# The residual add after a layer norm: split between VectorE and GpSimd, or whole on VectorE

### What is the reference?

```python
def _layernorm(x, axis=-1, eps=1e-5):
    m = jnp.mean(x, axis=axis, keepdims=True)
    v = jnp.var(x, axis=axis, keepdims=True)
    return (x - m) / jnp.sqrt(v + eps)

# x: (8, 2048, 1024) float32
# attn(x): bound = circ_conv(x, bind_key)
#          hologram[t] = sum over s <= t of sigmoid(decay)**(t-s) * bound[s]
#          return x + gate * circ_corr(hologram, unbind_key)
# ffn(x):  h = silu(x @ wg.T) * (x @ wu.T)          # HIDDEN = 3072
#          return h @ wd.T                          # int weights / 127
x = x + _layernorm(attn(_layernorm(x)))
x = x + _layernorm(ffn(_layernorm(x)))
```

### What does the change do?

The residual add in `lnacc_s3`, which both the retrieval stage and the down projection call, becomes one VectorE instruction over all 1024 columns. The GpSimd instruction goes, and with it every wait on the GP semaphore. The function still returns a pair, with 0 in the second place.

```diff
@@ lnacc_s1
         if t_free_dv:
             w("scalar", "DV", t_free_dv[0])
-            w("scalar", "GP", t_free_dv[1])
@@ lnacc_s3
         w("vector", "SC", sc_nrm)
         w("vector", "DV", x_war_dv)
-        dv_xadd = op("vector", lambda e: e.tensor_tensor(
-            Xt[:, 0:512], Xt[:, 0:512], Tb[:, 0:512], ALU.add), "DV")
-        w("gpsimd", "SC", sc_nrm)
-        gp_xadd = op("gpsimd", lambda e: e.tensor_tensor(
-            Xt[:, 512:1024], Xt[:, 512:1024], Tb[:, 512:1024], ALU.add), "GP")
-        return sc_nrm, (dv_xadd, gp_xadd)
+        dv_xadd = op("vector", lambda e: e.tensor_tensor(Xt[:], Xt[:], Tb[:], ALU.add), "DV")
+        return sc_nrm, (dv_xadd, 0)
@@ between the retrieval stage and the feed-forward part
-    w("gpsimd", "GP", dv_xattn[15][1])
-    w("scalar", "GP", dv_xattn[15][1])
-    w("vector", "GP", dv_xattn[15][1])
@@ emit_ln2
             w("vector", "DV", dv_xattn[t][0])
-            w("vector", "GP", dv_xattn[t][1])
@@ dn_stage3
             w("sync", "DV", dv_xfin[t][0])
-            w("sync", "GP", dv_xfin[t][1])
             dma("sync", out[t, :, :], X[t][:], "ST")
```

### What does the profiler show before the change?

How to read it: one execution, slowest core, us unless ns; L and a number is a source line. 1 busy time by engine, 2 the same in 40 slices (tenths; PEclk the granted TensorE clock), 3 DMA queues, 4 the chain that set the end, 5 groups by cost and what they waited for, 6 DMA issues and landing times.

```text
span 851.3 us, 8551 instructions; the slowest of 8 cores (841.9 to 851.3 us)
## 1 busy us (share of the span) xinstructions
PE 682.7 (80%) x3024; PEld 300.1 (35%) x3024; DVE 263.6 (31%) x595; ACT 208.6 (25%) x309; POOL 80.9 (10%) x96
## 2 busy tenths in 40 slices
PE   0575898996301899799999998765999999999992
PEld 0122322442101344244444443422444444444441
DVE  1345320465556215311111132431111121112333
ACT  2012322334333310321121223321121111112221
POOL 2000000132330000000000010011000000001111
PEclk9878655999855699899999999696999999999997
DMA  8979600000003044244441011004444444400111
GB/s 209 219 202 164 114 1 1 0 1 1 1 0 50 3 75 80 44 77 78 79 81 32 1 50 50 25 36 94 80 80 82 75 75 75 74 1 25 51 50 74
DMA packets 13145, 53.40 MB, mean 63 GB/s; under 512 B 1472, under 2 KB 1472, under 8 KB 12848
## 3 DMA queue, kind: packets, MB, share of 16 engines
q0 software_dynamic: 8496, 36.08, 25.3%
q1 hardware_dynamic: 4608, 16.78, 5.8%
HBM read 80.12 MB, written 8.39 MB: 104 GB/s over the span
## 4 chain that ended last, share of the span: by engine, by line
PE 70%; DVE 10%; DMA 6%; ACT 6%; issue 6%; POOL 1%; DVEq 0%; ACTq 0%; POOLq 0%
PE pg L647 20%; PE pu L655 19%; PE pu L725 10%; PE pf L725 10%; DMA cubb<-cuT 5%; PE pb L366 4%; DVE sqd L422 4%; PE cp L241 2%; ACT t1a L443 2%; PE pt L590 2%; ACT t1a L415 1%; PE pb L361 1%; DVE x2t L594 1%; DVE sta L555 1%; PE pr L489 1%
## 5 line engine op out<-in xcount | busy, mean ns | idle before, releaser
L647 PE MATMUL pg<-x2t,wgu 128*128 128x512 bf16 x768 | 181.0, 390 | 25.1 <-DMA wgu<-wgu 17.8
L655 PE MATMUL pu<-x2t,wgu 128*128 128x512 bf16 x768 | 173.6, 379 | 0.0
L668 ACT ACTIVATE sil<-pg,z 128x512 bf16<-128x512 f32 x96 | 65.6, 688 | 245.7 <-PE pg L647 245.7
L647 PEld LDWEIGHTS pg<-x2t,wgu 128*128 128x128 bf16 x768 | 76.3, 100 | 122.8 <-issue 38.3
L655 PEld LDWEIGHTS pu<-x2t,wgu 128*128 128x128 bf16 x768 | 75.2, 98 | 90.6
L674 DVE SCALAR_TENSOR_TENSOR xw<-sil,pu 128x512 bf16<-128x512 bf16 x64 | 43.7, 687 | 185.1 <-PE pu L655 183.8
L489 PE MATMUL pr<-hc,zt 128*128 128x512 bf16 x256 | 64.0, 395 | 10.8 <-ACT t1a L415 9.9
L241 PE MATMUL cp<-cubb,cbtb 128*128 128x512 bf16 x128 | 38.6, 474 | 36.4 <-DMA cubb<-cuT 34.6
L590 PE MATMUL pt<-idb_s,x2s 128*128 128x128 bf16 x128 | 16.2, 305 | 61.9 <-ACT x2s L580 48.6
L725 PE MATMUL pf<-wdtb,xw 128*128 128x512 bf16 x256 | 57.9, 379 | 2.1 <-DVE hc L674 2.1
L725 PE MATMUL pu<-wdtb,xw 128*128 128x512 bf16 x256 | 59.2, 385 | 0.0
(11 more groups left out here) (93 smaller groups left out, 489.6 us busy)
## 6 DMA issues: line engine op xcount, KB each, us to landing
wgu<-wgu POOLq DMA_DIRECT2D x48, 512.0 KB, 5.2
x<-xin SPq DMA_DIRECT2D x16, 512.0 KB, 34.3
out<-x SPq DMA_DIRECT2D x16, 512.0 KB, 2.6
wdtb<-wdt POOLq DMA_DIRECT2D x1, 6144.0 KB, 40.9
cbtb<-cbt POOLq DMA_DIRECT2D x4, 512.0 KB, 27.7
cubb<-cuT POOLq DMA_DIRECT2D x4, 512.0 KB, 32.7
cstf_s<-cstf POOLq DMA_DIRECT2D x1, 257.0 KB, 7.8
cstb_s<-cstb POOLq DMA_DIRECT2D x1, 128.0 KB, 8.3
```

The lines of the kernel that those rows point to most:

```text
L647: pe_g[eta][c] = op("tensor", lambda e, sl=sl, c=c, d=d: e.matmul(PG[sl][:, 512 * c:512 * c + 512], WGU[sl][:, 128 * d:128 * d + 128], X2T ...
L655: pe_u[eta][c] = op("tensor", lambda e, sl=sl, c=c, d=d: e.matmul(PU[sl][:, 512 * c:512 * c + 512], WGU[sl][:, 1024 + 128 * d:1024 + 128 * ...
L668: sc_sil[eta][c] = op("scalar", lambda e, sl=sl, c=c: e.activation(SIL[sl][:, 512 * c:512 * c + 512], PG[sl][:, 512 * c:512 * c + 512], AF ...
```

### How fast was the old version?

| | before |
|---|---|
| median of 3 runs (lowest to highest) | 852.0 us (851.87 to 853.28) |
| the profiled execution, its own time | 853.06 us |
| its span on the slowest core | 851.3 us |
| PE busy | 682.7 us (80%) |
| DVE (VectorE) busy | 263.6 us (31%) |
| ACT (ScalarE) busy | 208.6 us (25%) |
| POOL (GpSimd) busy | 80.9 us (10%) |
| L447 DVE add, T1F, x16 | mean 1758 ns |
| L450 POOL add, T1A, x16 | mean 1773 ns |
| L450 POOL add, T1F, x16 | mean 1261 ns |
| chain that ended last | PE 70%, DVE 10%, DMA 6%, ACT 6%, issue 6%, POOL 1% |

### Did it help?

Change in run time: -3.3%.

The changed kernel takes 824.6 us (median of 10 runs) against 851.9 us for the kernel before (10 runs): a ratio of 0.967, with a 95% interval of 0.966 to 0.969. The gain is 27.3 us, three times the 8.6 us of the forecast. The profiled execution took 825.2 us, its slowest core 823.6 us. Medians are over all runs of a kernel, while ratios and their intervals leave out executions in which the cores of one die ran slower at a lower clock, so that the two can differ by about 1 us.

A forecast was written before the change was run, and what follows sets the result against it. In the retrieval stage it took the chain over VectorE's sum of squares, two ScalarE passes and small scalar steps as pacing, not TensorE. Terms 6.6 + 0.9 + 1.1 = 8.6 us, from 852.0 to 843.4 us; range 840.5 to 846.5 us.

The forecast's parts named there:

- The step that failed: Down projection: the adds hide behind the matmuls, so a shorter or longer add there is worth nothing.
- the last two adds: Very end of the kernel: full add at 1.22 us instead of 1.78 us, 0.56 us per tile, 1.1 us together.
- the two terms: Retrieval stage: 6.6 us over 14 steady tiles, and about 0.9 us at its end, without GpSimd's last add and hand-over.
- The short term: Retrieval stage, steady state: sum of squares loses 1.00 us, add gains 0.53 us; 0.47 us less per tile, 6.6 us over 14.
- The feared other side: Retrieval stage: sum of squares stays 2.22 us, slow for another reason than GpSimd; kernel takes 857.4 us; chance of slower 0.04.

### Why the prediction found the direction but only a third of the gain

**The main cause of the gain: GpSimd's program order.** GpSimd issues the weight loads of the feed-forward part, and it works through its list in order. In the kernel before, its eight adds of the first half's down projection stand between the last load of that half and the first two of the next. So two loads whose buffers had been free for the whole down projection, over 100 us, were issued only behind the last add. The first landed 7.7 us later, and TensorE stood for 16 to 18 us on every core, where it stands for 1.6 us in the changed kernel. Taking the adds off GpSimd lets those loads go early. Shown both ways: the changed kernel with the two loads made to wait for the last add again took 842.3 us instead of 824.6 us, and the kernel before, with its split adds but with the two loads placed ahead of them, took 836.6 us instead of 852.5 us. The Trainium skill, on the page "PSUM — Partial Sum Buffer", section "Engine vs sequencer instructions", says that GpSimd's queue is strictly first in, first out; the trace agrees, with the loads issued at 576.11 us, behind an add that began at 574.91 us.

**The step that failed.** The prediction said that the adds of the down projection hide behind the matmuls, so that changing them there is worth nothing. That is true of the adds' durations: from the first matmul of the last down projection to the start of its last add, the kernel takes 91.8 us with split adds and 91.2 us with whole ones. It is false of what stands behind the adds in the same queue. The prediction followed what waits for an add's result and did not ask what else GpSimd had to do. With the add whole in the down projection alone, the kernel took 833.4 us instead of 852.5 us, 19.2 us less, where this step allowed the 1.1 us of the last two adds. The page of before had the row for it: 17.8 of the 25.1 us that TensorE idled ahead of the gate matmuls were a wait for the weights, though a whole down projection lay between in which to load them.

**A second part of the same cause: the clock behind the wait.** In the kernel before, TensorE's granted clock was 0.63 of full speed on average in the idle stretch (566 to 584 us) and 0.70 in the next 6 us, between its two levels of 1.2 and 2.4 GHz. The first 16 gate matmuls took 5.35 us there; in the changed kernel, which kept a granted clock of 1.00 through the seam, they took 3.61 us. The whole gate and up stretch of the second half became 1.3 us shorter, and it did so too when only the loads were moved (168.4 us against 169.6 us).

**The retrieval stage: mechanism right, size a little low.** The prediction said that VectorE's sum of squares was held up by about 1.0 us by GpSimd's add, that the full add would cost 0.53 us more than the half, and that the stage would gain 6.6 us in steady state and 0.9 us at its end. Measured: on average over the 16 tiles the sum of squares fell from 2097 to 1215 ns, the full add took 1225 ns (priced at 1.22 us), a tile takes 5.63 us instead of 6.12 us, and the stage became 8.3 us shorter, against the 7.5 us of the two terms. With only this stage's add made whole the kernel took 844.0 us, 8.5 us less than before. The short term was the steady one: the 15 steps between the 16 adds of the stage became 7.4 us shorter together on the slowest cores, 0.49 us each on average, where 14 steps of 0.47 us had been counted. From the start of the last add to the first transpose it became 0.9 us less (18.6 to 17.7 us), as forecast. The feared other side, that the sum of squares was slow for another reason, is refuted: with the add made whole in this stage alone it took 1216 ns beside the same work on ScalarE and TensorE, and with the add kept split in this stage alone 2098 ns.

The Trainium skill, "SBUF — State Buffer", section "Who interferes with whom", says that a VectorE instruction with two SBUF inputs contends with a GpSimd instruction that reads SBUF, and calls the ports that they share an exclusive lock. The traces come within 0.15 us of that in both orders. A GpSimd add runs from 220.28 to 222.05 us, and the sum of squares begun at 220.91 us ends 1.08 us behind it, at 223.13 us, where alone it takes 1.22 us in all. At the end of the kernel VectorE's half add begins 0.02 us behind GpSimd's, ends 0.54 us behind it and takes 1.78 us, not 0.69 us. And where VectorE's half add began first and ran another 0.65 us, GpSimd's took 1.77 us, not 1.26 us.

**The end: right in part.** The forecast had 1.1 us from the two last adds. The traces show them, as 0.6 us in the stretch up to the last add and 0.55 us in the last add itself (1.78 to 1.23 us). But the time from the end of the last add to the end of the span also fell, from 5.0 us (6.76 less 1.78) to 3.0 us (4.21 less 1.23), and for this the prediction had no term. The last store is not slower: it takes 2.6 us from issue to landing in both. What ended last before was the DRAIN with which the program closes on GpSimd: it started with GpSimd's last add, took 6.28 us and ended 1.7 us after the last store had landed; in the changed kernel it had ended 102 us before the store landed, and the span ended 0.3 us after the store. These 2 us follow the split in the down projection: in the kernel before, in the one with only the loads moved and in the one with only the retrieval stage whole, this DRAIN takes 6.28 us on all 8 cores and ends 1.5 to 1.7 us behind the store; in the three kernels with the add whole there it is over some 100 us earlier. From the start of the last add to the end the first three take 6.8, 6.8 and 6.5 us, the others 4.2 us. That is read from the order of the rows, and no run changed the end alone. Why the DRAIN lasts 5.0 us beyond GpSimd's add no row shows.

**What is not accounted to anything.** The first gate and up stretch is 1.5 us shorter by the medians, but the cores overlap (177.3 to 180.4 us before, 176.9 to 179.7 us after), so it may be the spread of the clock. The start of the kernel differs from core to core by more than the retrieval gain, and so the sum of the stretches, 29.5 us, isn't the 27.3 us of the slowest cores.

### What carries over to other kernels?

When work is moved off an engine, list what else is in that engine's queue, DMA issues first, and ask which of them had been held although their buffers were free. A wait for a load just behind a long stretch without loads points to a queue in the wrong order and not to a slow transfer, as it was here: look for the issue and for what its engine did before it. And before splitting an elementwise operation between VectorE and GpSimd, compare the same VectorE instruction where GpSimd is busy and where it is idle; here the split cost 1.0 us on the next instruction and saved 0.53 us on the add. At the end of a kernel, compare the landing of the last store with the end of the span, and look at which engine was the last to finish.

### What did the runs show of the hardware that was not expected?

A loss from idle time goes on behind it: after 17.84 us without matmuls, the first 16 took 5.35 us instead of 3.61 us, with a mean granted clock of 0.70 over those 6 us. And an add on GpSimd for the last tile lengthens the end of the kernel beyond its own 1.26 us: GpSimd's closing DRAIN ended 6.28 us after that add had begun, 1.7 us after the last store had landed, and the span ended 5.0 us after VectorE's last add instead of 3.0 us. Why the DRAIN takes so long is not settled.
